# Issuing the next tile's front first, and larger weight tiles in two projections

## What was changed

Three edits. The loop over row tiles in the key/value stage is split into a front (load, transposes, matmuls into pdkv) and a back (all that follows), and the front of tile t+1 is emitted ahead of the back of tile t. A wob buffer holds 8 blocks of 128 rows of w_o in place of 4, so that a pair uses 4 loads of 4 MB in place of 8 of 2 MB. A wdnb buffer holds 4 blocks of 128 rows in place of one, so that a pass uses 8 loads of 1 MB in place of 32 of 256 KB.

```diff
-        for t in range(n1):
+        def p1_front(t):
             par = t % 2
...
                 tok_xfb_free[par] = mmt
-
-            if not (parts & 4):
-                continue
+            return mmt if (parts & 2) else None
+
+        def p1_back(t, mmt):
+            nonlocal tok_kv_free, tok_kdone, tok_tt1, tok_tt4
+            nonlocal tok_tgam_prev
+            par = t % 2
+            if not (parts & 4) or mmt is None:
+                return
             ps = pdkv[par]
...
+        mm_prev = p1_front(0) if n1 > 0 else None
+        for t in range(n1):
+            mm_next = p1_front(t + 1) if t + 1 < n1 else None
+            p1_back(t, mm_prev)
+            mm_prev = mm_next
...
-        wob = [mk(s4, f"wob{i}", (P, 4 * D), BF16) for i in range(2)]
+        wob = [mk(s4, f"wob{i}", (P, 8 * D), BF16) for i in range(2)]
...
-            for hg in range(8):
+            for hg in range(4):
                 wpar = hg % 2
-                wsrc = ap3(wo_bf_dram.tensor, hg * 4 * P * D,
-                           [[D, P], [P * D, 4], [1, D]])
+                wsrc = ap3(wo_bf_dram.tensor, hg * 8 * P * D,
+                           [[D, P], [P * D, 8], [1, D]])
...
-                for hh4 in range(4):
-                    hv = hg * 4 + hh4
+                for hh4 in range(8):
+                    hv = hg * 8 + hh4
...
-        wdnb = [mk(s5, f"wdnb{i}", (P, 1024), BF16) for i in range(2)]
+        wdnb = [mk(s5, f"wdnb{i}", (P, 4096), BF16) for i in range(2)]
...
-                for ic in range(32):
-                    par = ic % 2
-                    tl = k.dma("sync", wdnb[par][:],
-                               wdnT_d.ap()[ic * P:(ic + 1) * P,
-                                           half * 1024:(half + 1) * 1024],
+                for icg in range(8):
+                    par = icg % 2
+                    wsrc = ap3(wdnT_d, icg * 512 * D + half * 1024,
+                               [[D, P], [P * D, 4], [1, 1024]])
+                    tl = k.dma("sync", wdnb[par][:], wsrc,
                                waits=(k.tok.get(f"wdn_free{par}"), t_hq),
                                sem=f"s_wo{par}")
...
+                    for ic4 in range(4):
+                        ic = icg * 4 + ic4
+                        for qs in range(4):
...
+                                    inc="s_pe" if (qs, hh, ic4) == (3, 1, 3)
+                                    else None)
                     k.tok[f"wdn_free{par}"] = ("s_pe", k.cnt["s_pe"])
```

More of the change, by code:

```diff
@@ L401, in build_program @@
                 if not (parts & 2):
-                    continue
+                    return None
                 mmt = None
@@ L1201, in build_program @@
                                waits=(k.tok.get(f"wdn_free{par}"), t_hq),
                                sem=f"s_wo{par}")
[L1203 to L1214, removed]
+                    for ic4 in range(4):
+                        ic = icg * 4 + ic4
+                        for qs in range(4):
+                            qsub = qq * 4 + qs
+                            for hh in range(2):
+                                mml = k.mm(
+                                    pdn[qs * 2 + hh][:],
+                                    hbuf[:, qsub * IFF + ic * 128:
+                                         qsub * IFF + (ic + 1) * 128],
+                                    wdnb[par][:, ic4 * 1024 + hh * 512:
+                                              ic4 * 1024 + (hh + 1) * 512],
+                                    ic == 0, ic == 31,
+                                    waits=[tl, t_hq]
+                                    + (pdnfree[qs * 2 + hh]
+                                       if ic == 0 else []),
+                                    inc="s_pe" if (qs, hh, ic4) == (3, 1, 3)
+                                    else None)
```

## The computation

```python
ckv_kr = x @ w_dkv
ckv = _t5_layer_norm(ckv_kr[..., :CKV], gamma_kv)
k_rope = _rope(ckv_kr[..., CKV:][:, None, :, :])
kv = ckv @ w_ukv
...
out = jnp.einsum('bgrqk,bgkv->bgrqv', attn, v_states)
return out @ w_o
...
h = _bitlinear(hidden_states, w_up, bits)
h = jnp.square(jax.nn.relu(h))
out = _bitlinear(h, w_down, bits)
...
x = _layernorm(x + attn_ref, axis=-1)
x = _layernorm(x + ffn_ref, axis=-1)
```

## Baseline

| before | value |
|---|---|
| time, median of 2 runs | 4279.67 us (4275.42 to 4283.91) |
| profiled execution, time | 4284.63 us |
| its span, slowest core (core 3) | 4283.1 us |
| spans of the 8 cores | 4236.1 to 4283.1 us |
| busy: TensorE, VectorE, ScalarE | 2014.5, 1202.5, 770.0 us |
| loads wob, 2048 KB each | 32, median 9.1 us from issue to landing |
| loads wlf from w_up, 1024 KB each | 32, median 4.8 us |
| loads wdnb, 256 KB each | 128, median 2.7 us |

### Profiler output for the unedited kernel

How to read it: one execution, slowest core, us unless ns; L and a number is a source line. 1 busy time by engine, 2 the same in 40 slices (tenths; PEclk the granted TensorE clock), 3 DMA queues, 4 the chain that set the end, 5 groups by cost and what they waited for, 6 DMA issues and landing times.

```text
span 4283.1 us, 29219 instructions; the slowest of 8 cores (4236.1 to 4283.1 us)
## 1 busy us (share of the span) xinstructions
PE 2014.5 (47%) x8568; PEld 838.3 (20%) x8568; DVE 1202.5 (28%) x2296; ACT 770.0 (18%) x1097; POOL 205.4 (5%) x182
## 2 busy tenths in 40 slices
PE   0033333323344454355656666455543776247662
PEld 0022222101111111111111211122222332222220
DVE  0044444434433322422222122111115111650102
ACT  0022222211111221022333333100011111110101
POOL 0000000000111111001010010000000000000000
PEclk9965555555566766577777777777775888569886
DMA  7844444310222223012121111456651110003342
GB/s 89 116 131 134 136 135 135 108 30 20 89 98 89 85 78 88 20 40 79 59 69 49 56 62 54 139 200 216 216 195 60 53 45 20 0 27 116 125 124 81
DMA packets 98203, 392.79 MB, mean 92 GB/s; under 512 B 7488, under 2 KB 23872, under 8 KB 74752
## 3 DMA queue, kind: packets, MB, share of 16 engines
q0 software_dynamic: 19712, 101.49, 11.0%
q10 hardware_dynamic: 23040, 159.39, 11.0%
q1 hardware_dynamic: 55296, 130.04, 9.3%
HBM read 372.08 MB, written 75.50 MB: 104 GB/s over the span
## 4 chain that ended last, share of the span: by engine, by line
PE 36%; DVE 23%; DMA 17%; issue 8%; ACT 7%; another core or an unknown queue 4%; POOL 3%; DVEq 1%; ACTq 0%; POOLq 0%; SPq 0%
PE pso L104 11%; PE pup L104 9%; DMA wdnb<-wdnT_d 4%; PE plq L104 4%; PE pw L104 4%; ACT scrA L125 3%; DMA wob<-wo_bf_dram 3%; POOL wqb L136 3%; DVE l L155 3%; PE ptrw L108 2%; PE pdkv L104 2%; DMA wqf<-w_down 2%; DMA wqf<-w_up 2%; ACT dumpb L125 2%
## 5 line engine op out<-in xcount | busy, mean ns | idle before, releaser
L125 ACT ACTIVATE e<-pso,negB 128x512 bf16<-128x512 f32 x576 | 395.8, 687 | 1064.0 <-PE pso L104 1060.6
L104 PE MATMUL pso<-e,vt 128*128 128x512 bf16 x1152 | 377.9, 412 | 0.0
L108 PE MATMUL ptrw<-iden,wqb 128*128 128x128 bf16 x1024 | 129.5, 307 | 453.4 <-POOL wqb L136 385.8
L104 PE MATMUL pw<-wob,otb 128*128 128x512 bf16 x1024 | 242.6, 399 | 182.7 <-DMA otb<-outf_dram 124.5
L104 PE MATMUL pup<-wdnb,hbuf 128*128 128x512 bf16 x1024 | 260.3, 405 | 117.6 <-DMA wdnb<-wdnT_d 88.3
L104 PE MATMUL pup<-wqs,xqf 128*128 128x512 bf16 x1024 | 252.7, 404 | 66.0 <-ACT scrA L125 64.9
L104 PE MATMUL plq<-e,onescb 128*1 128x512 bf16 x576 | 233.1, 405 | 56.7 <-DVE e L140 36.2
L104 PE MATMUL pso<-q,kf 128*128 128x512 bf16 x576 | 242.4, 432 | 1.0 <-DVE negB L112 1.0
L140 DVE TENSOR_TENSOR e<-e,masks 128x512 bf16<-128x512 bf16 x128 | 54.4, 425 | 632.6 <-ACT e L125 632.6
L108 PE MATMUL pup<-idenf,scrA 128*128 128x128 f32 x384 | 92.0, 420 | 263.7 <-DVE scrA L136 259.9
L108 PE MATMUL ptr<-iden,xb 128*128 128x128 bf16 x512 | 65.5, 308 | 297.5 <-DMA xb<-x_seq 214.2
(11 more groups left out here) (143 smaller groups left out, 1946.5 us busy)
## 6 DMA issues: line engine op xcount, KB each, us to landing
wob<-wo_bf_dram SPq DMA_DIRECT2D x32, 2048.0 KB, 9.1
wlf<-w_up ACTq DMA_DIRECT2D x32, 1024.0 KB, 4.8
wlf<-w_down ACTq DMA_DIRECT2D x32, 1024.0 KB, 5.0
wqf<-w_up ACTq DMA_DIRECT2D x32, 1024.0 KB, 4.9
wqf<-w_down ACTq DMA_DIRECT2D x32, 1024.0 KB, 5.1
wdnb<-wdnT_d SPq DMA_DIRECT2D x128, 256.0 KB, 2.7
wo_bf_dram<-w_o POOLq DMA_DIRECT2D x1, 16384.0 KB, 152.0
xb<-x_seq POOLq DMA_DIRECT2D x32, 512.0 KB, 5.2
```

The source lines that it names most:

```text
L104: lambda e: e.matmul(ps, lhsT, rhs, start=start, stop=stop),
L108: return self.emit("tensor", lambda e: e.transpose(ps, src, iden), waits, inc=inc)
L125: lambda e: e.activation(dst, src, func, **kw),
```

## Timing with the edit

Faster: a run takes 3.8% less time than it did.

The changed kernel takes 4116.06 us (median of 11 runs, 4107.34 to 4169.06) against 4283.58 us (10 runs): a ratio of 0.9621 with a 95% interval of 0.9591 to 0.9651. Eight of the eleven runs took 4107 to 4117 us; the longest was in a slower state of the chip, which the ratio leaves out, and the two at 4155 us are counted in it. The forecast was 4100 us with a range of 4060 to 4155.

The account below looks back on a forecast made before the run. It took a TensorE-VectorE chain to bound key/value tiles, weight loads the output projection, and 256 KB loads starving TensorE the down projection: 4280 - 86 + 6 - 100 = 4100 us, range 4060 to 4155.

Parts of the forecast that it names:

- sum of -180 us: Whole kernel: key/value stage -86, output projection +6 and down projection -100 us, taking 4280 to 4100 us.
- The down projection, forecast at -100 us: Down projection: -88 us of load waits and -33 of matmul time, 21 given back for lower clock and longer first load.
- The key/value stage, forecast at -86 us: Key/value stage: the 3.15 us wait for pdkv leaves the chain, saving 2.7 us a tile over 32 tiles.
- The 2.7: Key/value stage: us saved per tile, with ScalarE nearly tight at about 0.2 us slack and late weight loads showing.
- The output projection, forecast at +6 us: Output projection: prefetching half a pair's groups saves some stalls, but the first lands later and competes with otb loads; +6 us.
- strongest way to no gain: ScalarE's loads eat the first saving, otb loads slip 10 us a pair, down projection gains half: about 4270 us; within 2%, 0.05.

## Afterwards

### Why the prediction was right, and which terms were off

**Main cause.** The kernel became 3.8% faster because two waits left the path that sets the end, in two stages. In the down projection two buffers of 256 KB let a weight load start only when TensorE had left a buffer, so its landing of 2.7 us was exposed behind 1.9 us of matmuls: with the loads of 1 MB alone the kernel took 4199.68 us against 4291.92 (92.2 us less). In the key/value stage VectorE waited 3.15 us a tile for the matmuls of the same tile; with the next tile's front issued ahead, alone, the kernel took 4207.63 us against 4286.32 (78.7 us less). The traces put the whole change at -97.9 and -72.7 us in those two stages, of -177.5 us in the span. The forecast's mechanisms hold in both. That its sum of -180 us came so near to that is partly luck: it put the key/value stage 13 us too low and the output projection 14 us too high.

**The down projection, forecast at -100 us: right, -97.9 in the trace.** The forecast took away 88 us of waiting for loads and 33 of busy time that it put down to short matmul bursts, and gave back 21 for a lower clock and a longer first load. The rows show the waits for wdnb at 88.3 before and 9.6 after, the busy time of the matmuls at 260.3 and 233.8 us (21 of 1024 records are missing after; with eight small buffers all are there, and it is 234.7), and TensorE's waits for VectorE's evictions between the passes at 28.5 and 36.1: -78.7 - 26.5 + 7.6 = -97.6. Each term was mis-sized, by 9, 7 and 13 us, and the errors cancelled. The clock was not lower: weighted over TensorE's bursts in the four passes it was 0.91 before and 0.95 after, so that the bursts' fall of 26 us is in part the clock's (an estimate from these shares: 11 us) and in part the short bursts' (at a clock of 1.00, 8 matmuls took 1.89 us, 236 ns each, and in the output projection 64 took 13.97, 218 ns each). The first load's wait did grow, from 5.94 to 8.70 us. The size of the gain hangs on the execution of before: the stage takes 448.4 us in the profile of before, and 434.7 to 441.5 in four other kernels that left it alone, so that 84 to 98 us is the fair statement.

**The mechanism there: work to cover a landing, not the size of a load.** Eight buffers of the old 256 KB gave 4198.74 us, and two of 1 MB gave 4199.68. The Trainium skill, "DMA: Bandwidth & Descriptors", section "Bandwidth", advises transfers of 1 MiB and more for 75% of peak bandwidth and above; this stage did not need that, since with more buffers small loads did as well. Its section "Anatomy of one DMA" states about 2.0 us fixed plus bytes over 436 GB/s, a fit to loads that GpSimd issued, while these are issued by SyncE. By that page of the Trainium skill an estimate for 256 KB is 2.6 us and for 1 MB 4.4 us; the rows have medians of 2.7 and 5.0. The Trainium skill, on the same page, section "Rules for kernel authors", says to issue a transfer early and wait late, and the run with eight buffers agrees (TensorE's waits for these loads were 6.6 us, against 88.3).

**The key/value stage, forecast at -86 us: right in kind, too large by 13.** The forecast was 2.7 us a tile over 32 tiles. The mean period went from 19.43 to 16.97 us, 2.46 a tile over 31 steps or -76 us, and the first Square (ScalarE's first step in the layernorm of a tile) comes 3.7 us later after the first x load (the second tile's front now stands ahead of the first tile's back), a fill that the forecast had not priced: -76 + 4 = -72. The 2.7 assumed that ScalarE would just fit, with 0.2 us of its slack left and late loads showing. The slack went to nothing, because ScalarE waited longer for its loads. The stage moved its bytes at 131 GB/s in place of 118, but that this is why the loads came later is not shown. The waits of ScalarE, before and after, in the same stretch of the stage (us in total, times, longest):

```profile
ACT dumpb L125 <- DMA wlf<-w_down: 134.6, 26, 5.5
...
ACT dumpb L125 <- DMA wlf<-w_up: 121.6, 26, 5.0
...
ACT dumpb L125 <- DVE vec L167: 83.9, 26, 3.7
```

```profile
ACT dumpb L125 <- DMA wlf<-w_down: 154.4, 29, 5.6
...
ACT dumpb L125 <- DMA wlf<-w_up: 156.4, 30, 5.9
...
ACT dumpb L125 <- DVE vec L167: 0.2, 1, 0.2
```

A load of w_up was waited for 121.6 / 26 = 4.68 us before and 156.4 / 30 = 5.21 after, one of w_down 5.18 and 5.32: 0.68 us more a tile. ScalarE's idle time before the Square was 83.9 / 26 = 3.23 us, so its own round took 19.43 - 3.23 = 16.2 us before; with 0.68 more it comes to 16.9, and the period is 16.97. So a new wait took back part of the gain. It is shown by a run: with the front ahead and both weight loads issued early the kernel took 4176.43 us, 31.2 less than with the front ahead alone, at a period of 16.18 us; the same early loads without the front ahead changed nothing (4284.49 against 4286.32). The granted clock is no rival here: on the profiled cores it was 0.54 in this stage before, 0.78 after and 0.52 with the front alone (where the stage took 646.0 us against 643.0 after), but a tile's sixteen matmuls took 2.72 us in all three.

**The output projection, forecast at +6 us: wrong sign, small.** The step that failed is that a first group of weights that lands later, and its contention with the loads of the attention output (otb), would outweigh the prefetch. Both show (one pair of otb loads takes 23.8 us in place of 18.7; ahead of the four pairs TensorE waited 157 us before and 181 with the 4 MB loads alone), but inside the pairs its waits fell from 25 to 6 us, so that the sum is almost even (182.6 and 187.0), and the matmuls' busy time fell by about 10 us, which the forecast had not considered. That fall is the clock's: weighted over TensorE's bursts it was 0.92 before, in 23 bursts, and 0.96 in 11 with the 4 MB loads alone, and busy time times clock is 224 and 223 us. The stage took 437.7 us in the changed kernel and 439.8 with this edit alone; it took 445.4 to 453.7 in the traces of the six kernels with 2 MB loads. By the times alone the edit is 0.998 with an interval of 0.9959 to 1.0002, so no more than a small gain can be claimed.

**The slower alternatives.** The forecast's strongest way to no gain had ScalarE's loads eat all of the first saving and the down projection gain only half. The first happened in part: with the front ahead alone, ScalarE's loads cost 31 us of what could be had. The second did not.

**Left open.** The three ratios of the edits alone (0.9811, 0.9774 and 0.998) multiply to 0.957, and the whole change measured 0.9621 (0.9591 to 0.9651), while its profiled execution is 0.9586 of before. The mean of its eight runs between 4107 and 4117 us is 0.960 of before, and the intervals of the single edits are up to 0.004 to either side, so the gap is not clear of noise. They were timed on different occasions, and these runs do not tell whether the edits overlap.

### What to carry to other kernels

When a change takes an engine's wait off the chain, work out the full round of every other engine of that loop, with its blocking loads at the length that they have after the change (5.21 us for w_up here, and 4.68 before); the next limit, ScalarE's loads, was met while the chain behind it would have allowed 0.9 us a tile less (17.08 to 16.18 us with the loads early). Where a load's landing outlasts the work on one buffer, compare it with the work held in all the other buffers: more buffers and larger loads gave the same time here. Where busy time changes and the work does not, set the granted clock of the busy stretches beside their lengths before looking for another cause. Read a period from the first and last of many tiles and not from one, and price the fill of a software pipeline.

### What was not expected of the hardware

Loads of 256 KB kept a landing of 2.8 us with eight buffers, as against 2.7 with two, and fed matmuls that consume one in about 1.8 us without a stall. And 1024 matmuls of the same shape in the output projection were busy for 242.6 us between 23 waits and for 232.5 us between 11, because the clock granted in their bursts was 0.92 and then 0.96. In the key/value stage the recorded clock did not go with the matmuls' length: from 360 to 460 us it was 0.53 before and 1.00 in the changed kernel, and the sixteen matmuls of a tile took 2.72 us in both; why is not shown.
